# Holding back 40 instead of 84 gathered-row sums until the next lookup begins

**Profile.** One profiled execution on the slowest core, in us unless ns is written; L12 is line 12 of the kernel. 1 busy time (PEld: TensorE's weight loads), 2 busy tenths in 40 slices (PEclk: granted clock), 3 DMA queues, 4 the chain that ended last, 5 costly groups with the idle time before them and its releaser, 6 DMA issues. The chain is left out here.

```text
span 10404.7 us, 146591 instructions
## 1 busy us (share of the span) xinstructions
PE 5049.6 (49%) x22416; PEld 3598.0 (35%) x22416; DVE 7652.4 (74%) x28523; ACT 2401.8 (23%) x4508; POOL 7611.0 (73%) x8013
## 2 busy tenths in 40 slices
PE   5343445364554635545364453645445364442426
PEld 3232333243333423333243333433333243331325
DVE  3877687777878777786776877777786776867565
ACT  2121222122222212222122222222222122221213
POOL 0776777777777777777777777777777777777775
PEclk7666667676666757666576665767667676665657
DMA  1333333333333333333333333333333333333333
GB/s 53 108 109 92 109 110 108 109 110 109 110 109 108 110 109 110 109 108 110 109 110 109 110 108 109 110 109 109 109 108 109 109 110 109 109 108 108 109 108 86
DMA packets 487737, 1108.75 MB, mean 107 GB/s; under 512 B 181097, under 2 KB 230385, under 8 KB 486386
## 3 DMA queue, kind: packets, MB, share of 16 engines
q0 software_dynamic: 384000, 1049.09, 34.8%
q1 hardware_dynamic: 79634, 38.82, 1.4%
q10 hardware_dynamic: 23136, 11.47, 0.4%
HBM read 1094.46 MB, written 4.19 MB: 106 GB/s over the span
## 5 line engine op out<-in xcount | busy, mean ns | idle before, releaser
L1204 POOL DMA_INDIRECT ring<-in_table_dram,idx_cur x8000 | 7609.0, 951 | 2735.9 <-issue 1850.6
L1257 DVE SCALAR_TENSOR_TENSOR ps<-ring,wgt_cur,ps 128x256 f32<-128x256 f32 x7104 | 3182.1, 485 | 1738.5 <-DMA ring<-in_table_dram,idx_cur 1688.3
L321 PE MATMUL ps<-wbig,tmps 128*128 128x128 f32 (+1 forms) x8832 | 1290.6, 328 | 1210.0 <-ACT tmps L1093 954.0
L321 PEld LDWEIGHTS ps<-wbig,tmps 128*128 128x128 f32 (+1 forms) x8832 | 1221.5, 238 | 1661.8 <-ACT tmps L1093 987.2
L484 PE MATMUL ps<-ident,xn 128*128 128x128 f32 x512 | 144.8, 435 | 1569.1 <-DVE xn L465 1569.1
L321 PE MATMUL ps<-xq,wbig 128*128 128x128 f32 x2048 | 470.3, 412 | 834.1 <-DVE place L1131 567.1
L321 PEld LDWEIGHTS ps<-xq,wbig 128*128 128x128 f32 x2048 | 419.9, 309 | 882.6 <-DVE place L1131 571.5
L321 PE MATMUL ps<-xnT,wbig 128*128 128x512 f32 (+5 forms) x1054 | 695.5, 759 | 45.9 <-ACT xnT L478 33.1
L659 ACT ACTIVATE tmps<-ps,cols 128x512 f32<-128x512 f32 (+2 forms) x646 | 427.7, 662 | 1079.8 <-PE ps L321 1078.8
L484 PEld LDWEIGHTS ps<-ident,xn 128*128 128x128 f32 x512 | 91.4, 216 | 1599.6 <-DVE xn L465 1595.5
L670 DVE SCALAR_TENSOR_TENSOR x<-ps,sml,x 128x128 f32<-128x128 f32 x1408 | 397.4, 344 | 143.7 <-PE ps L321 130.6
(11 more groups left out here) (244 smaller groups left out, 9038.5 us busy)
## 6 DMA issues: line engine op xcount, KB each, us to landing
sync_rows<-in_table_dram SPq DMA_DIRECT2D x24576, 1.0 KB
ring<-in_table_dram,idx_cur POOLq DMA_INDIRECT x8000
wbig<-in_wbig_dram SPq DMA_DIRECT2D x1, 10027.0 KB, 29.1
out_dram<-x ACTq DMA_DIRECT2D x15, 256.0 KB, 3.0
adj_row<-in_adj_dram ACTq DMA_DIRECT2D x14, 256.0 KB
b_all<-place_cur SPq DMA_DIRECT2D x192, 0.5 KB
x<-in_x_dram ACTq DMA_DIRECT2D x12, 256.0 KB, 3.0
wbig<-in_wbig_dram SPq DMA_DIRECT2D x1, 1793.5 KB
```

The costliest lines, as they stand in the source:

```text
L321: return nc.tensor.matmul(out, lhsT, rhs, start=start, stop=stop, skip_group_check=True)
L1204: pool.indirect_dma_start(ring[:, g % RING, :], None, table_d, bass.IndirectOffsetOnAxis(lookup_slot(idx_cur, t)[:, c:c + 1], 0))\
L1257: nc.vector.scalar_tensor_tensor(acc, row, w, acc, ALU.mult, ALU.add)\
```

**Timings so far.**

| what | value |
|---|---|
| median of 3 runs | 10409.04 us (10403.23 to 10428.39) |
| the profiled execution: time, span | 10406.52 us, 10404.7 us |
| VectorE (DVE) busy | 7652.4 us, 74% |
| GpSimd (POOL) busy | 7611.0 us, 73% |
| TensorE matmul (PE) busy | 5049.6 us, 49% |
| ScalarE (ACT) busy | 2401.8 us, 23% |
| GpSimd gathers (L1204) | 8000, mean 951 ns, idle before them 2735.9 us |

**Reference program.**

```python
x = x + _L2_ffn_ref(_layernorm(x), Wq_pk, pk_keys, Wq, keys_table, values_table, Wo)

kv_scores, indices = _pk(x, Wq_pk, pk_keys)        # top 16 of 128 x 128 pairs of keys, per head
ind = indices + offsets[None, None, :, None]
k = jnp.einsum('bnhk,bnhkd->bnhd', kv_scores, keys_table[ind])
v = jnp.einsum('bnhk,bnhkd->bnhd', kv_scores, values_table[ind])
sim = jnp.einsum('bihd,bjhd->bhij', q, k)
...                                                # causal softmax over heads, times v, times Wo
```

**Patch.** One constant is changed. It is read in `fill`, while VectorE's program is laid out, so it moves sums from one place in VectorE's instruction order to another. No operation is added or taken away.

```diff
 PACE = 0.84
-RESERVE = 84
+RESERVE = 40
```

**After the run.** The kernel needs nearly the same time, 0.27% less.

With 40 rows held back the kernel takes 10379.57 us in the median against 10405.43 us before, both over 11 runs. The ratio is 0.9973, with a 95% interval of 0.9964 to 0.9983: 25.9 us faster, within 18 to 37 us. The forecast was 10385 us.

A forecast was written before the change was run, and what follows sets the result against it. GpSimd's gathers were taken to set the time, with one 39.2 us loss from the reserve; less 15 us of remaining stalls, about 24 us gained, so 10385 us, range 10368 to 10412.

The forecast's parts named there:

- one loss, 39.2 us in the second pass: GpSimd's gathers: the whole run's only lost time that counts, 39.2 us, put down to the reserve.
- the cap: Second pass: sums reach 428 of 512 rows mid-search; with 40 held back, 472, allowances reaching 471 as the search ends.
- 4 us ahead of the lookups: Second pass, before `early` starts: an estimated 4 us of GpSimd stall remains with 40 held back.
- 6 us for the fifth tile's numbers: Second pass: 6 us of stall, only 40 rows being left while the first lookup takes 33.4 us to its `idx_cur`.
- 5 us behind the second lookup: Second pass, behind the second lookup: 5 us of stall remain, since the 512 rows are used up early.
- 18 us later than before: VectorE's way in the second pass: 44 sums at about 0.41 us lengthen it by some 18 us.
- the 512 rows are used up early: Second pass, behind the second lookup: the reason given for an estimated 5 us of remaining stall.
- 517 sums for 512 rows: Later passes: allowances 616 x 0.84 = 517, so `early` starts with about 65 rows left, not 40; no starvation.
- the rival in which the ring fills behind each second lookup: 13 later passes: some 4 us lost each, 52 against 24 gained, 10437 us; slower by over 0.3% given 0.10.

**Why the prediction was right, and where a step of it was off.**

**The cause of the gain.** GpSimd sets this kernel's time: it issues 8000 gathers, one every 1.25 us, and after the first 1000 us no wait before one is longer than 0.3 us, before and after the change. The prediction said that only GpSimd's lost time counts, that the whole run holds one loss, 39.2 us in the second pass, and that the cap makes it. With 84 held back VectorE may sum only 428 of the four tiles' 512 rows until the next lookups begin: sums stop in the middle of a search, the ring of 18 buffers fills, and no gather can be issued until VectorE reaches these lookups. This was right, but for a second wait of 1.0 us right behind the first, and it is the cause of the gain. With 40 held back the waits in that place are 5.5 and 12.6 us; GpSimd's idle time falls by 22.3 us (2735.9 to 2713.6), and the kernel gains 25.9 us (18 to 37). With 84 put back in the second pass alone the wait is 39.4 us again, and 10404.5 us against 10409.28 us before is no difference clear of noise. With 40 in the second pass alone 17.6 us are gained in one set of runs and 19.7 us in another, in which the change itself gained 24.4 us.

GpSimd goes from one gather to the next after 0.3 us, while the 16 DMA engines are busy 38 to 39% of the time from 4000 to 7000 us. So lost issue time on GpSimd is not won back later, and a stall in a single pass shows in full at the end: 22.1 us less of stalls in the second pass, 22.3 us less of idle time in the whole run. The Trainium skill, in Perfetto Trace Analysis, section "What 'DMA-bound' means", counts among the bounds the engine that issues transfers: its window in a profile is the making of descriptors, not the moving of data. The traces agree, as the DMA engines' busy share shows.

**The sum of the stalls that stay.** The prediction put them at 4 us ahead of the lookups, 6 us for the fifth tile's numbers and 5 us behind the second lookup of the pass's end (the sixth tile's), 15 us in all, and 24 us of gain. Measured were 0 (nothing above 0.3 us), 5.5 and 12.6 us, 18.1 in all. That the total came near is luck in part, because two terms were off in opposite ways:

- *4 us ahead of the lookups: too much.* VectorE was taken to begin them 18 us later than before, for 44 sums at 0.41 us each. It began 14.7 us later. In the attention step in between VectorE waited on TensorE for 5.89 and 6.72 us before, 3.94 and 5.84 us now: 2.8 us of the added work went into idle time. It is a tight place: with 52 held back, so 12 sums fewer ahead of the lookups, the same term was 12.6 us, where 9 us had been reckoned.
- *5 us behind the second lookup: too little.* The step "the 512 rows are used up early" was right, and by itself costs 5.2 us. It missed a wait: VectorE stands 7.3 us for the last three rows of the fourth tile, which SyncE fetches. SyncE's program has the last 32 of that tile's 384 transfers behind a wait for the fifth tile's places, which VectorE writes at the end of the fifth tile's lookup, at 891.4 us. The transfers start at 895.7 us, and VectorE, by then in the sixth tile's lookup, stands until 907.7 us. With those transfers put ahead of the wait VectorE's 7.3 us are gone and GpSimd's stall falls from 12.6 to 5.2 us. VectorE does nothing between 900.4 and 907.7 us: all that stands behind such a sum, the second lookup too, is held up. The Trainium skill says so in PSUM — Partial Sum Buffer, section "Engine vs sequencer instructions": VectorE's queue is strictly first in, first out. The trace agrees in this place.

**The later passes.** The prediction said that 40 hardly acts there, since the allowances of a pass come to 517 sums for 512 rows and the lookups begin with some 65 rows left, enough for the first lookup. The trace has 66 rows left there in each of these passes, 84 to 86 before the change. GpSimd has no wait over 0.3 us there, so the rival in which the ring fills behind each second lookup (4 us each, 52 us in all) did not come about. Nor do the later passes gain: the run with 40 there alone is 4.8 us under its before, with an interval of 15 us under to 5 us over. The cap of 84 does cost something there once the second pass no longer stalls: with 84 kept in them and 40 in the second, the third pass has a stall of 2.3 us in one profile and 2.7 us in another.

**What stays open.** Between the two profiles 7.5 us come of shorter gathers (7609.0 to 7601.5 us in all, a mean of 951 and 950 ns). The median is 946 ns in both; 7 of the 7.5 us lie in the few gathers that take over 960 ns, 310 before and 293 after. Some of these stand beside certain operations of VectorE: 15 of the 16 gathers that ran beside its line 978 took over 960 ns, in both kernels. So the order of VectorE's work may move the total by some microseconds. This is not shown: the time beyond 960 ns is 32.6 to 40.0 us in the four profiles with 40 in the later passes and 39.8 to 42.6 us in the three with 84, and the two ranges meet.

**What to carry to other kernels.**

An engine that frees the bound one's buffers in a small ring, and also prepares its next batch, must neither stop too early (the ring fills) nor use up its stock before the next batch can be issued (the hands are empty): look for the longest single waits of the bound engine and the one pass in which they lie, since a total over a uniform run hides them. Here 39.2 us in one pass, and 1.0 us right behind, were the whole of the loss, and the later passes still have 66 rows left when their lookups begin. Before a reserve is cut, follow every other queue that serves the same stock: a transfer that stands behind a wait for the next batch turns the end of the reserve into a circle, and by the program's order a still smaller one, which would ask for the fourth tile's last rows within the fifth tile's lookup, would have VectorE wait for its own result; this was argued from the code and not run.

**What the runs showed of the hardware that was not expected.**

The pace of the gathers is not quite fixed: the same program of the change ran in 10378.24 us and then, in the same set, nine times in 10397 to 10407 us. Of the slower runs none of this program was profiled, but one of the kernel with 40 in the second pass alone was, in the same set. Its median gather took 949 ns, in all seven other profiles 946 ns, and GpSimd's one memory fill (line 1387) took 572 ns against 567 or 568 ns, while VectorE's sums of line 1257 kept their median of 484 ns. From 4000 to 7000 us, with no wait over 0.3 us, it has 2384 gathers against 2391 in the profile of the change. Over 8000 gathers 3 ns are 24 us, as much as this change gains, so only medians of several runs that were taken together can show it.
